# An edge sort in three passes of 15 keys on 16-bit pieces in place of two passes of 57 keys on packed values

## What was changed

The second list's targets and sources are no longer packed into one number. Target and source, each less 2048, are moved as two 16-bit floats, so that a column takes two left matrices of 128 x 128 and one right matrix of 128 x 288, all f16, and two f16 matmuls into two PSUM banks. The target is sorted by three digits of base 15 in three passes in place of two digits of base 57. A pass has a stage of digits (15 comparisons, scans in three pieces of 5 x 288 elements), a stage of ranks, and 288 columns. The first pass's ranks are made ahead of the MLP and its columns run in the MLP where the edges were counted before; the second pass follows on the MLP, ahead of the first gather; the third runs in the gather: digits beside chunks 0 to 59, ranks beside 62 to 119, and two columns beside each chunk from 120 to 263. The loops over the chunks are written out, one-hot weights are made up to six chunks ahead with eight buffers in place of four, and ScalarE copies the gather's indices. The edges of each node are counted beside the experts, on the sorted list, and the matmuls of the carries stand behind the last expert group instead of inside the last but one.

```diff
-KEYS2 = 57
+BASE, DIGITS = 15, 3
...
-SC2 = 24
-PT = C2 // SC2
-assert CH // 16 == 2 * PT + 3
-PASS_AT = (1, PT + 3)
+RING, LEAD = 6, 6
+PREFIX_AT, COLUMNS_AT = 60, 120
...
-        lhs = [cut(RR, 9408 + P * s, P) for s in range(6)]
-        rhs = [cut(RT, 4608 + C2 * s, C2) for s in range(6)]
+        lhs = [cut(RT, 5376 + P * s, P).bitcast(F16) for s in range(RING)]
+        rhs = [cut(RR, 10240 + C2 // 2 * s, C2 // 2).bitcast(F16) for s in range(RING)]
...
+            gp.wait_ge(op_done, 8 + T)
...
+            act.wait_ge(recs_back, 16)
+            act.activation(POSI[:, :], REC[:, 0:CH, 0], ACT.Copy).then_inc(chunks_ready, 1)
...
-            def histogram(g, columns):
-                known = isinstance(g, int)
-                for j in columns:
-                    pe.wait_ge(hist_ready, g * HC + j + 1)
-                    mm(B[6][:, 0:T], of_place[j % 8], of_tile[j % 8], start=(known and g == 0 and j == 0),
-                       stop=(known and g == GROUPS - 1 and j == HC - 1), skip_group_check=True).then_inc(hist_used, 1)
+            def columns(n, some):
+                for c in some:
+                    pe.wait_ge(perm_ready, n * C2 + c + 1)
+                    mm(B[6][:, 0:C2], lhs[c % RING][:, 0:P], rhs[c % RING], start=(c == 0), stop=(c == C2 - 1), skip_group_check=True)
+                    mm(B[7][:, 0:C2], lhs[c % RING][:, P:2 * P], rhs[c % RING], start=(c == 0), stop=(c == C2 - 1),
+                       skip_group_check=True).then_inc(perm_used, 1)
+            prefix(2, BASE)
...
-                        histogram(g, range(3 * m, 3 * m + 3))
+                        columns(0, range(HC * g + 3 * m, HC * g + 3 * m + 3))
...
-            prefix(2, T)
-            prefix(3, KEYS2)
...
+            prefix(3, BASE)
+            columns(1, range(C2))
+            for j in range(CH):
+                pe.wait_ge(sw_ready, j + 1)
+                pe.wait_ge(slot[j % 16], 16 * (j // 16 + 1))
+                if j % 2 == 0:
+                    pe.wait_ge(seg_added, j // 2 + 1)
+                mm(B[j // 2 % 4][:, 0:D], SW[j % 8], ROWS[j % 16], start=(j % 2 == 0), stop=(j % 2 == 1)).then_inc(seg_done, 1)
+                if j == PREFIX_AT:
+                    prefix(4, BASE)
+                if COLUMNS_AT < j <= COLUMNS_AT + C2 // 2:
+                    c = 2 * (j - 1 - COLUMNS_AT)
+                    columns(2, (c, c + 1))
...
+                    if tiles == 4:
+                        histogram(g, range(12 * e + 3 * m, 12 * e + 3 * m + 3))
...
-            def moe(g, tiles, between=(None, None)):
+            def moe(g, tiles):
                 first(g, 0, tiles)
                 for e in range(NE):
                     if e + 1 < NE:
                         first(g, e + 1, tiles)
                     second(g, e, tiles)
-                    if e < 2 and between[e]:
-                        between[e]()
-            with pe.Fori(0, GROUPS - 1) as g:
+            moe(0, 4)
+            with pe.Fori(1, GROUPS - 1) as g:
                 moe(g, 4)
-            moe(GROUPS - 1, 4, (carry_scores, carry_sums))
+            moe(GROUPS - 1, 4)
+            prefix(5, T)
             moe(GROUPS, 1)
+            carry_scores()
+            carry_sums()
...
+            def digits(n):
+                hi, q2, digit = K0[:, 0:C2], K2[:, 0:C2], K16[:, 0:C2]
+                if n < 2:
+                    floor_div(hi, DSTS[:, :], BASE)
+                if n > 0:
+                    floor_div(q2, DSTS[:, :], BASE * BASE)
+                yield
+                if n == 0:
+                    v(stt(digit, hi, -float(BASE), DSTS[:, :], ALU.mult, ALU.add))
+                elif n == 1:
+                    v(stt(digit, q2, -float(BASE), hi, ALU.mult, ALU.add))
+                else:
+                    v(cp(digit, q2))
+                for key in range(BASE):
+                    v.go(ts(digit_is[:, key * C2:(key + 1) * C2], digit, float(key), None, ALU.is_equal))
+                    if key % 3 == 2:
+                        yield
+                v.join()
+                some = BASE // 3 * C2
+                for third in range(3):
+                    of = slice(third * some, (third + 1) * some)
+                    v.go(scan(digits_upto[:, of], digit_is[:, of], digit_is[:, of], 0.0, ALU.add, ALU.max))
+                    yield
+                v.join()
+                count, at_end = (cnts[:, i, 0:BASE].rearrange("p (a b) -> p a b", a=3) for i in range(2))
+                v(cp(cnts[:, 1, 0:BASE], digits_upto.rearrange("p (k c) -> p k c", c=C2)[:, :, C2 - 1]))
+                v(cp(count[:, :, 0:1], at_end[:, :, 0:1]))
+                tt(count[:, :, 1:BASE // 3], at_end[:, :, 1:BASE // 3], at_end[:, :, 0:BASE // 3 - 1],
+                   ALU.subtract).then_inc(cnt_ready, 1)
+                yield
+            def ranks(n):
+                ve.wait_ge(pre_ready, 2 + n)
+                count, at_end, total, upto, start, shift = (cnts[:, i, 0:BASE] for i in range(6))
+                v(cp(total, B[7][:, 64:64 + BASE]))
+                v(scan(upto, total, total, 0.0, ALU.add, ALU.max))
+                yield
+                v(tt(start, upto, total, ALU.subtract))
+                v(tt(shift, start, B[7][:, 0:BASE], ALU.add))
+                yield
+                v(tt(shift, shift, at_end, ALU.subtract))
+                v(stt(shift, shift, -1.0, count, ALU.add, ALU.add))
+                yield
+                pos = K2[:, 0:C2]
+                for keys in (range(8), range(8, BASE)):
+                    for q, key in enumerate(keys):
+                        of = slice(key * C2, (key + 1) * C2)
+                        v.go(stt(picked[:, q, :], digits_upto[:, of], shift[:, key:key + 1], digit_is[:, of], ALU.add, ALU.mult))
+                        if q % 2 == 1:
+                            yield
+                    v.join()
+                    left = len(keys)
+                    while left > 2:
+                        keep = (left + 1) // 2
+                        v(tt(picked[:, 0:left - keep, :], picked[:, 0:left - keep, :], picked[:, keep:left, :], ALU.add))
+                        left = keep
+                        yield
+                    if keys[0] == 0:
+                        v(tt(pos, picked[:, 0, :], picked[:, 1, :], ALU.add))
+                    else:
+                        v(tt(pos, pos, picked[:, 0, :], ALU.add))
+                        v(tt(pos, pos, picked[:, 1, :], ALU.add))
+                    yield
+                floor_div(K0[:, 0:C2], pos, C2)
+                yield
+                v(stt(K1[:, 0:C2], K0[:, 0:C2], -float(C2), pos, ALU.mult, ALU.add))
+            def move(n, some):
+                for c in some:
+                    ve.wait_ge(perm_used, n * C2 + c + 1)
+                    ts(lhs[c % RING][:, 0:P], iota[:, 0:P], K0[:, c:c + 1], DST_OFF[:, c:c + 1], ALU.is_equal, ALU.mult)
+                    ts(lhs[c % RING][:, P:2 * P], iota[:, 0:P], K0[:, c:c + 1], SRC_OFF[:, c:c + 1], ALU.is_equal, ALU.mult)
+                    ts(rhs[c % RING], iota[:, 0:C2], K1[:, c:c + 1], None, ALU.is_equal).then_inc(perm_ready, 1)
+            def moved(n):
+                ve.wait_ge(perm_used, RING + (n + 1) * C2)
+                v(cp(DST_OFF, B[6][:, 0:C2]))
+                v(cp(SRC_OFF, B[7][:, 0:C2]))
+                v(ts(DSTS[:, :], DST_OFF, 2048.0, None, ALU.add))
...
-                    count_edges(g, range(HC // 2))
+                    move(0, range(HC * g, HC * g + HC // 2))
...
-                        count_edges(g, range(HC // 2 + 6 * j, HC // 2 + 6 * j + 6))
+                        move(0, range(HC * g + HC // 2 + 6 * j, HC * g + HC // 2 + 6 * j + 6))
...
-            v(cp(KI[:, 0:C2], VAL[:, :]))
-            decode(KI[:, 0:C2])
-            floor_div(K1[:, 0:C2], DSTS[:, :], P)
-            v(stt(K0[:, 0:C2], K1[:, 0:C2], -float(P), DSTS[:, :], ALU.mult, ALU.add))
+            at_once(digits(0))
+            at_once(ranks(0))
             groups_ahead(ve, center2, mlp_added)
             ve.wait_ge(op_added, 2 + T)
...
+            moved(0)
+            at_once(digits(1))
+            at_once(ranks(1))
             v(ve.memset(AG, 0.0))
-            def start_gathers():
-                ve.wait_ge(recs_back, 16)
-                v(cp(POSI[:, :], REC[:, 0:CH, 0]))
-                ve.sem_inc(chunks_ready, 1)
-            def sort_places(k, meanwhile):
-                hi = K0[:, 0:C2]
-                floor_div(hi, DSTS[:, :], KEYS2)
-                if k == 0:
-                    v(stt(K16[:, 0:C2], hi, -float(KEYS2), DSTS[:, :], ALU.mult, ALU.add))
-                else:
-                    v(cp(K16[:, 0:C2], hi))
-                positions(3 + k, C2, KEYS2, 19, 9, tmp_2, K2[:, 0:C2], False, meanwhile)
-                floor_div(K0[:, 0:C2], K2[:, 0:C2], C2)
-                v(stt(K1[:, 0:C2], K0[:, 0:C2], -float(C2), K2[:, 0:C2], ALU.mult, ALU.add))
-            def sorted_values():
-                v(cp(VAL[:, :], B[6][:, 0:C2]))
```

(182 more changed lines are left out.)

38 lines of the change are left out of this document (16 added, 22 removed).

## The computation

```
xn = layernorm(x)                                # 3125 nodes x 256
# 1. graph convolution, 50,000 edges
agg = segment_sum(edge_weight * (xn @ H(weight))[dst], src)
gnn = tanh(batchnorm(agg))
# 2. mixer: linear attention over 3125 rows, then an MLP of width 1024
fx  = attention(layernorm(xn)) + xn
mix = gelu(layernorm(fx) @ W1 + b1) @ W2 + b2 + fx
x   = x + gnn + mix
# 3. graph attention (32,768 edges and one loop per node), used as gates
#    of four experts, of which two are taken for each node
h = (layernorm(x) @ W_gat)                       # 4 heads x 4 experts
e = leaky_relu(a_src[src] + a_dst[dst])
alpha = softmax of e over the edges of each dst
scores = layernorm(segment_sum(h[src] * alpha, dst)).mean(heads)
x = x + sum over the top 2 experts of gate * (gelu(xn3 @ W1e) @ W2e)
```

## Baseline

| what | us |
|---|---|
| median of 3 runs | 2109.56 |
| lowest, highest | 2107.54, 2117.84 |
| the profiled execution's own time | 2110.51 |
| its span | 2108.7 |

### One profiled run, no edit

How to read it: one execution, slowest core, us unless ns; L and a number is a source line. 1 busy time by engine, 2 the same in 40 slices (tenths; PEclk the granted TensorE clock), 3 DMA queues, 4 the chain that set the end, 5 groups by cost and what they waited for, 6 DMA issues and landing times.

```text
span 2108.7 us, 23593 instructions
## 1 busy us (share of the span) xinstructions
PE 1344.6 (64%) x5193; PEld 896.2 (42%) x5193; DVE 1232.6 (58%) x3494; ACT 274.7 (13%) x565; POOL 1186.3 (56%) x1176
## 2 busy tenths in 40 slices
PE   0008869997000289999222999984699999604748
PEld 0006525665000156666111666663666666402524
DVE  2984556665904899999888999986500000009344
ACT  0004223221000000000000000003323333101221
POOL 1067777777976177666661766630077777760320
PEclk9999859999555599999655999996599999856856
DMA  4001200000001033333020333362011111100461
GB/s 117 5 2 41 64 2 2 3 3 2 1 2 58 19 104 104 97 95 92 28 65 15 100 92 97 93 68 69 6 40 47 47 45 50 40 9 10 169 193 51
DMA packets 95413, 113.11 MB, mean 54 GB/s; under 512 B 37920, under 2 KB 78594, under 8 KB 95234
## 3 DMA queue, kind: packets, MB, share of 16 engines
q0 software_dynamic: 44976, 70.13, 13.2%
q1 hardware_dynamic: 41322, 40.97, 5.9%
q10 hardware_dynamic: 9064, 1.43, 0.4%
HBM read 87.31 MB, written 25.13 MB: 53 GB/s over the span
## 4 chain that ended last, share of the span: by engine, by line
POOL 34%; DVE 20%; issue 20%; PE 17%; DVEq 6%; DMA 2%; SPq 1%; ACT 0%; POOLq 0%; ACTq 0%
POOL recs L469 20%; POOL RR L487 13%; PE bank L806 6%; PE bank L816 5%; DVE RT L1230 3%; DVE RR L1017 3%; DVE RR L986 3%; DVEq L1236 3%; DVE RR L1255 2%; DVE RT L1256 2%; DVE RR L1014 2%; PE bank L940 1%; PE bank L939 1%; POOL RR L495 1%; DVE XN L1243 1%
## 5 line engine op out<-in xcount | busy, mean ns | idle before, releaser
L478 POOL DMA_INDIRECT RT<-table,POSI x440 | 454.5, 1033 | 289.5 <-PE bank L816 204.6
L469 POOL DMA_INDIRECT recs<-RS,POSI x392 | 420.6, 1073 | 226.5 <-issue 123.2
L816 PE MATMUL bank<-RT 128*128 128x256 f32 x880 | 266.4, 396 | 273.7 <-DVE RT L1230 273.7
L487 POOL DMA_INDIRECT RR<-table,SRCSI x288 | 272.8, 947 | 219.1 <-DMA table<-RS 128.3
L806 PE MATMUL bank<-RT,RR 128*128 128x288 f32 x1152 | 384.2, 434 | 0.7 <-DVE RT L1256 0.5
L816 PEld LDWEIGHTS bank<-RT 128*128 128x128 f32 x880 | 168.9, 197 | 332.5 <-DVE RT L1230 245.7
L1256 DVE TENSOR_SCALAR RT<-iota,K,VAL 128x288 f32<-128x288 f16 x576 | 258.0, 448 | 0.1
L806 PEld LDWEIGHTS bank<-RT,RR 128*128 128x128 f32 x1152 | 189.3, 189 | 113.8 <-DVE RT L1256 101.7
L1368 DVE TENSOR_TENSOR RR<-RR 128x1152 f32<-128x1152 f32 x1 | 1.4, 1359 | 363.2 <-DMA RR<-table,SRCSI 363.2
L890 PE MATMUL bank<-XN,RQ 128*128 (+2 forms) x448 | 184.8, 567 | 17.6 <-ACT RT L614 17.3
L1230 DVE TENSOR_SCALAR RT<-iota,RS 128x128 f32<-128x128 f16 x442 | 165.0, 378 | 53.1 <-issue 50.1
(11 more groups left out here) (315 smaller groups left out, 1566.4 us busy)
## 6 DMA issues: line engine op xcount, KB each, us to landing
RT<-table,POSI POOLq DMA_INDIRECT x440, 2.8
recs<-RS,POSI POOLq DMA_INDIRECT x392
y_dram<-ring_n SPq DMA_DIRECT2D x24, 256.0 KB, 2.2
y_dram<-ring_t SPq DMA_DIRECT2D x24, 256.0 KB, 2.2
RR<-table,SRCSI POOLq DMA_INDIRECT x288, 2.3
RQ<-in_L_ffn_W SPq DMA_DIRECT2D x2, 2048.0 KB, 11.3
RQ<-y_dram SPq DMA_DIRECT2D x8, 512.0 KB, 7.8
RR<-y_dram POOLq DMA_DIRECT2D x8, 512.0 KB, 11.5
```

The costliest lines, as they stand in the source:

```text
L469: gp.indirect_dma_start(recs, at_index(POSI, c), REC[:, c, :], None).then_inc(scattered[h], 16)
L478: gp.indirect_dma_start(ROWS[j % 16], None, table1, at_index(POSI, j)).then_inc(slot[j % 16], 16)
L487: gp.indirect_dma_start(G[:, c, :], None, table2, at_index(SRCSI, c)).then_inc(rows2_in[h], 16)
L816: mm(B[s // 2 % 4][:, 0:D], SW[s % 4], ROWS[s], start=(s % 2 == 0), stop=(s % 2 == 1)).then_inc(seg_done, 1)
```

## Forecast, written ahead of the run

Bound in turn by PE in the MLP, the scatters and DVE's two passes, with POOL then pacing the gather; gather end 1372 instead of 1416, so 2110 - 44 + 8 = 2074, with some loss 2078 us, 2040 to 2118 eight times in ten.

## On the chip

Slower: a run takes 0.97% more time than it did.

| | before | after |
|---|---|---|
| median, 20 runs each, us | 2108.18 | 2137.16 |
| lowest, highest, us | 2095.77, 2123.67 | 2110.92, 2141.02 |
| the profiled execution's own time, us | 2110.51 | 2138.74 |
| its span, us | 2108.7 | 2136.7 |

The changed kernel is slower: the ratio of after to before is 1.0097, 95% interval 1.0066 to 1.0128 (the medians differ by 1.37%). Its times stand in two groups, 7 of 20 runs between 2111 and 2124 us and 13 between 2125 and 2141, nearly all of these near 2138.

What follows compares the result with a forecast made beforehand.

Steps and rivals of the forecast that it cites:

- the price of a column: Sort passes: a column of three f16 writes, one starting every 0.22 us, was put at about 0.55 us.
- the forecast end of the gather: First gather: it was to end near 1372 us instead of 1416.
- The MLP's term: MLP: two f16 matmuls replace the count's, 0.18 us more per column, plus 50 us; end near 591 instead of 511.
- in what was idle time: MLP: its later end, near 591 us, was to fall where DVE and PE had stood idle until about 655 us.
- 16 forecast: Scatters: with six 3 us scans replacing the 34 us f16 scan, they should end some 16 us sooner.
- POOL's pace sets the floor of the gather: First gather from 790 us: POOL sets the pace, 1.28 us per indirect DMA, 543 us for 424 chunks.
- the third pass lies over it: Third pass beside the gather: 1.5 us per chunk over 144 chunks, plus 30 us, and its scans plus 9.
- the count beside the experts is cheap: Experts: the count adds about 20 us of PE, mostly held in PE's waits; some 8 us show at the end.
- The way to slower: Writes don't overlap, 0.87 us a column; pass two and third pass each 90 us longer, end near 2250; slower overall 0.17.

## Afterwards

### Why the prediction was wrong

Forecast were 2078 us and a gain; measured were 2137 us and a loss of 0.97% (interval 0.66 to 1.28).

**The main cause.** The second pass of the new sort stands alone between the MLP and the first gather. Its 288 columns take 188 us (642 to 830 us of the trace), DVE is busy for all of that, and POOL, which needs about 1.26 us for each of the gather's 440 fetches, stops behind the first 16, whose buffers it can't use again before PE has multiplied the first chunks. So the gather's first chunk comes at 832 us instead of 725, and the pass that the gather then carries, one less than before, gives only 84 of these 107 us back. That makes 23 of the 28 us between the two profiled executions; up to the last stage 8 are won back, and there 12 are lost. With the same columns put beside the gather's chunks, nothing left out, the last chunk came 107 us sooner (1331.5 instead of 1438.9 us) and the kernel took 2021.56 us, 4.6% less than the kernel before the change, which took 2116.41 us in the same series of runs.

**The step that failed: the price of a column.** The prediction read from the trace that an f16 comparison starts every 0.22 us, and then put a column of three such writes at 0.55 us. Three times 0.22 is 0.66, and the trace shows 0.65 from one column to the next. The fault was to allow for an overlap that the step between starts already holds. On the 576 columns outside the MLP the 0.10 us that are missing come to about 57 of the 67 us by which the forecast end of the gather (1372 us, measured 1438.9) was missed: pass two took 188 us and not 160, and the third pass 252 us and not 216 (its writes run from 974.8 to 1227.3 us, 1.75 us for each of 144 chunks, where 1.5 were forecast). With this price alone put right, the forecast of 2078 us would by its own sum have been 2135; that this lies so near the 2137 measured is luck, as the other misses, of up to 12 us each, nearly cancel.

The narrower writes of a column are no cheaper than the wide one: the 128 x 128 write, a comparison and a product, starts the next after 0.22 us, the 128 x 288 write, a comparison alone, after 0.21. The narrow writes' second operation accounts for this, and size counts for little: where the kernel before counts edges in the MLP, writes of one comparison start the next after 0.16 us at 128 columns and after 0.14 at 25 (start us, us):

```profile
365.65 0.24 DVE L1161 TENSOR_SCALAR RQ<-iota,K 128x128 f16<-128x128 f16 x1
365.81 0.23 DVE L1162 TENSOR_SCALAR RQ<-iota,K 128x25 f16<-128x25 f16 x1
365.95 0.24 DVE L1161 TENSOR_SCALAR RQ<-iota,K 128x128 f16<-128x128 f16 x1
```

The Trainium skill, VectorE: DVE Perf Modes, in the section on the TRN2 errata, says that operations from SBUF pay a fixed extra cost per instruction; the trace agrees, as the step of one comparison grows only from 0.14 to 0.21 us from 25 to 288 columns.

**The MLP's term was too small as well.** The columns of the first pass were put at 50 us more than the count that they replace; the MLP went from 203 to 263 us. The estimate took a third of 0.33 us for an f16 matmul, from 1152 records of f32 matmuls in 384.2 us. But those are two records to each of 576 matmuls, so that an f32 matmul takes 0.67 us by the same sum; two f16 matmuls took 0.25 us a column, where 0.22 were put. With that pass left out the first chunk came 75 us sooner and the last 73. The prediction was right that this is on the path; its words "in what was idle time" were not. Before the change DVE and PE were idle behind the MLP because they waited for the scatters, but in the changed kernel the MLP, the ranks and pass two together reach far beyond the scatters, whose end 17 us sooner (16 forecast) gained nothing.

**Right: POOL's pace sets the floor of the gather, and the third pass lies over it.** Two columns beside a chunk cost DVE more than POOL's 1.26 us per fetch. With one column beside each of 288 chunks the pass ran at 1.26 us per chunk, the gather ended 54 us sooner, and the kernel took 2069.18 us, 2.3% less than before the change. The prediction, with its cheaper column, had the excess at 30 us.

**Right: the count beside the experts is cheap.** From the second gather's last fetch to the write of the sums the chain shows 75.4 us before and 75.3 after; the 8 us that the prediction put there did not come. PE ended the experts 4 us behind POOL.

**Not in the prediction: the clock in the combination.** The last stage, the combination of the experts, took 75 us before and 88 us in the profiled execution after, at a granted clock of 0.50 to its end. This is 12 of the 28 us between the two profiled executions. The price of pass two and the other terms come from rows ahead of that stage.

**The way to slower** that was named, three writes that do not overlap at 0.87 us a column, was right in direction and wrong in mechanism: the writes do overlap, their durations are 0.29 to 0.31 us and the steps 0.21 to 0.22, and the loss is much smaller than its 140 us.

### What to carry to other kernels

Work that fills one engine's idle time is free only where no other engine waits for what stands behind it: ask which engine has the longest line of work left (here POOL, 440 fetches at 1.26 us), and put nothing in front of what starts it. Beside such a line, spread the other engine's work so that each step stays under the pace (0.65 + 0.41 us beside 1.26), and not twice as dense over half the length. The two moves that show this, 107 and 54 us at the gather's end, were each run alone and not together. For short DVE instructions count starts and multiply by the step from start to start, without a further discount.

### What the runs showed of the hardware that was not expected

A scan over two f16 operands on DVE holds up POOL's indirect DMAs by its full length: one scatter took 33.92 us beside a scan of about 34 us before, and three scans of about 3.1 us each made three scatters of 3.25, 2.75 and 2.74 us after, where others take 0.95. The Trainium skill, SBUF — State Buffer, in its section on SBUF's two separate sides, says that a DVE operation in a two-port mode, or one with two SBUF inputs against a GpSimd operation that reads SBUF, and GpSimd lock each other out of a shared port pair for a whole instruction; the scans, which read two SBUF inputs, agree. The f16 writes with one tensor input show nothing of it: beside them, with DVE busy for 245.28 of 246 us, a fetch still took 0.94 us (145.21 us for 154). The traces do not show in which mode these writes ran.

The granted clock of the combination varies from run to run at nearly the same work. It was 0.50 (1.2 GHz) for 83 us with PE busy for 82.50 of them in the changed kernel; before, it rose to full (2.4 GHz) 53 us into the stage; with the columns of the sort's first pass left out, some 12 us into it. Two windows of the kernel before, then two of that run (stretch, its us, busy us and instructions of PE, PEld, DVE, ACT and POOL, granted clock, DMA share, GB/s):

```profile
2070.00:2086.00 16.00, 16.00 (x34) 8.82 (x35) 4.63 (x10) 2.92 (x9) 0.00 (x0) 0.50 0.10 33
2086.00:2096.00 10.00, 10.00 (x38) 5.50 (x37) 6.13 (x13) 3.78 (x12) 0.00 (x0) 0.93 0.16 54
...
1973.00:1986.00 13.00, 12.44 (x29) 6.45 (x28) 3.16 (x8) 5.73 (x18) 0.00 (x0) 0.50 0.01 1
1986.00:2031.00 45.00, 39.52 (x147) 22.95 (x147) 25.82 (x55) 12.55 (x39) 0.00 (x0) 0.96 0.21 72
```

Without that pass the stage took some 56 us, 31 less than the 88 us at half clock. This is about as large as the step between the two groups of times of the changed kernel (2111 to 2124 us and 2125 to 2141 us), whose mean granted clocks were 0.824 and 0.812. That the groups are this clock rising or not is likely but not shown: no trace of a run of the lower group was taken, and what makes the clock rise stays open. How long PE stood idle ahead of the stage does not order the runs: 75.9 us in the changed kernel and 75.7 without the first pass, 42.7 before, and 32.8 with 100 further matmuls put ahead of the stage, after which the clock stayed at 0.50.
